# One kernel of two layers on one core: layer 1's 5x5 convolution put on pairs of image rows, with q, k, v read out of PSUM in pieces of 32 partitions

## The edit

The convolution goes by pairs of image rows: the 64 partitions of a block hold two rows of 32 pixels of one channel (before: one row of each of two channels), the columns of a matmul are 16 pairs of rows of 8 images, and 3 offsets of pairs take the place of 5 dy. A chunk is now 4 channels of each of 4 quadrants with 128 columns per matmul: 48 matmuls of 64x64 by 128 columns (before: 40 of 64x64 by 256). Bands come by 8 DMAs a chunk (4 before), 3456 bytes in each of two runs per partition (2720 before), and GpSimd's clearing of corners is gone. To bring the left and right half of an image row into one block of 64 partitions, ScalarE copies qkv out of PSUM in eight instructions of 32 partitions by 512 elements in place of one of 128 by 1024; in a Q unit relu(q) takes eight more in place of one. The mask of kv becomes eight instructions of 32 partitions, the two stores of each attention tile become eight, the pointwise blocks are made for one unit at a time, and layer 0 stores x with the left halves of 16 rows ahead of the right halves, which the last stage turns round. The diff, cut:

```diff
-BAND = 68
-TABLE = 32 * 5 * BAND
+TAPB = 72
+TAPW = 3 * TAPB
+TABLE = 2 * 32 * TAPW
...
-                    for g in range(4):
-                        rows = slice(32 * g, 32 * (g + 1))
-                        first = 29 + SIDE * (g % 2)
-                        for e in range(5):
-                            last = nc.gpsimd.tensor_copy(table[rows, :, :, first + e],
-                                                         dw[rows].rearrange("p u (y x) -> p u y x", x=5)[:, :, :, e])
+                    for row in range(2):
+                        for pair in range(3):
+                            for to in range(2):
+                                dy = 2 * (pair - 1) + row - to
+                                if abs(dy) > 2:
+                                    continue
+                                first = pair * TAPB + 58 + to
+                                for e in range(5):
+                                    last = nc.gpsimd.tensor_copy(table[:, :, row, first + 2 * e], dw[:, :, 5 * (dy + 2) + 4 - e])
                     last.then_inc(table_filled, 1)
                     pool.wait_ge(table_filled, 1)
-                    for u in range(12):
-                        pool.dma_start(io["tap_table"][u * 4 * TABLE:(u + 1) * 4 * TABLE].rearrange("(c k) -> c k", c=P),
-                                       table[:, u].rearrange("p y k -> p (y k)")).then_inc(table_out, 16)
+                    for g in range(2):
+                        for u in range(12):
+                            dst = io["tap_table"][(g * 12 + u) * 2 * TABLE:(g * 12 + u + 1) * 2 * TABLE]
+                            pool.dma_start(dst.rearrange("(r c k) -> c r k", r=2, c=64), table[64 * g:64 * (g + 1), u]).then_inc(table_out, 16)
...
-                    nc.scalar.activation(xh[m % 2][:], ys[m % 2][:], ACT.Copy).then_inc(x_evac, 1)
+                    nc.scalar.activation(by_half(xh[m % 2]), in_rows(ys[m % 2]), ACT.Copy).then_inc(x_evac, 1)
...
-                    nc.vector.tensor_tensor(xl[m % 2][:], ys[m % 2][:], xh[m % 2][:], ALU.subtract).then_inc(res_done, 1)
+                    nc.vector.tensor_tensor(by_half(xl[m % 2]), in_rows(ys[m % 2]), by_half(xh[m % 2]), ALU.subtract).then_inc(res_done, 1)
...
-        pwb = sb("w_pointwise_blocks", [P, UN, P])
-        mask = sb("head_mask", [P, VK])
+        pwb = sb("w_pointwise_blocks", [P, 2, 2, P])
+        pwc = sb("w_pointwise", [P, 2, UN, D1])
+        heads = sb("heads", [P, HPT])
+        mask = sb("block_mask", [P, BK])
         ident = sb("ident1", [P, P])
         xh, xl = [[t[:, i] for t in keep["x_pair"]] for i in range(2)]
-        raw = [sb(f"qkv1_{i}", [P, N]) for i in range(2)]
-        img = sb("rows_of_x", [P, SIDE, B, PAD])
-        tap = [sb(f"tap_band{i}", [P, 2, 2 * 5 * BAND]) for i in range(TBUF)]
-        inside = sb("band_inside", [P, 4])
-        cx = sb("conv_of_x", [P, 2, 16, B * SIDE])
-        cv = [sb(f"conv{i}", [P, N]) for i in range(2)]
-        kT = [sb(f"k_relu_t{i}", [P, NB, P]) for i in range(2)]
+        raw = [sb(f"qkv1_{i}", [P, 2, HALF]) for i in range(2)]
+        img = sb("pairs_of_rows", [P, 2, 32, B, PAIRS + 2])
+        tap = [sb(f"tap_band{i}", [P, 2, 4 * TAPW]) for i in range(TBUF)]
+        cx = sb("conv_of_x", [P, 2, 32, B * PAIRS])
+        cv = [sb(f"conv{i}", [P, 2, HALF]) for i in range(2)]
+        kT = [sb(f"k_relu_t{i}", [P, NB, P]) for i in range(KTS)]
         kTl = [sb(f"k_relu_t_back{i}", [P, NB, P]) for i in range(2)]
         vT = [sb(f"v_t{i}", [P, NB, VK]) for i in range(2)]
-        kv = sb("kv", [P, 2, B, VK])
+        kv = sb("kv_blocks", [P, B, 2, VK])
...
-                def clear_edges(m):
-
-                    pool.wait_ge(tap_in[m % TBUF], 64 * (m // TBUF + 1))
-                    edges = tap[m % TBUF][:].rearrange("p h (t k) -> p (h t) k", k=BAND)[:, :, SIDE - 2:SIDE + 2]
-                    nc.gpsimd.tensor_tensor(edges, edges, inside[:].unsqueeze(1).broadcast_to([P, 20, 4]),
-                                            ALU.mult).then_inc(tap_cut, 1)
-
                 def store_k(half, j, b):
                     n = 16 * j + 8 * half + b
                     pool.wait_ge(act_evac, act_no[("point", 3 * j, b) if half else ("turn", 3 * j, b)] + 1)
-                    pool.dma_start(io["k_scr"][half, j, b], kT[n % 2][:].rearrange("p i c -> p (i c)")).then_inc(k_stored[n % 2], 16)
+                    pool.dma_start(io["k_scr"][half, j, b], kT[n % KTS][:].rearrange("p i c -> p (i c)")).then_inc(k_stored[n % KTS], 16)
 
                 def store_att(half, j, b):
                     key = ("back", half, j, b)
                     n = back_no[key]
                     pool.wait_ge(dve_evac, dve_no[key] + 1)
-                    pool.dma_start(io["att_high"][b, :, half * HT + j, :], ah[n % 2][:]).then_inc(a_stored[n % 2], 16)
-                    pool.dma_start(io["att_low"][b, :, half * HT + j, :], al[n % 2][:]).then_inc(a_stored[n % 2], 16)
-
-                pool.wait_ge(blocks, 1)
-                for c in range(TBUF):
-                    clear_edges(c)
...
+                    for name, src in (("att_high", ah), ("att_low", al)):
+                        for q in range(4):
+                            x_half = q % 2 if half else 1 - q % 2
+                            dst = io[name][b, :, half * HT + j, x_half * HALF:(x_half + 1) * HALF]
+                            dst = dst.rearrange("(d a c) n -> a c d n" if half else "(a d c) n -> a c d n", a=2, d=2)[q // 2]
+                            rows = src[n % 2][32 * q:32 * (q + 1), :].rearrange("c (d n) -> c d n", d=2)
+                            pool.dma_start(dst, rows).then_inc(a_stored[n % 2], 16)
...
-                    c = m % CHUNKS
-                    for g in range(4):
-                        src = bass.AP(io["tap_table"].tensor, (m // CHUNKS * 4 + g) * TABLE + c * 10 * BAND,
-                                      [[1, 32], [TABLE // 2, 2], [1, 10 * BAND]])
-                        sp.dma_start(tap[m % TBUF][32 * g:32 * (g + 1)], src).then_inc(tap_in[m % TBUF], 16)
+                    u, c = m // CHUNKS, m % CHUNKS
+                    for part in range(8):
+                        g, r, row = part // 4, part // 2 % 2, 1 - part % 2
+                        table = ((g * UN + u) * 2 + row) * 2 * 32 * TAPW
+                        src = bass.AP(io["tap_table"].tensor, table + 4 * c * TAPW + 32 * r,
+                                      [[2, 16], [32 * TAPW, 2], [1, 4 * TAPW]])
+                        sp.dma_start(tap[m % TBUF][16 * part:16 * (part + 1)], src).then_inc(tap_in[m % TBUF], 16)
...
-                                                        xt[m % 2][:, t, half * HALF:(half + 1) * HALF],
+                                                        xt[m % 2][:, t, :].rearrange("p (a x n) -> p x a n", a=2, x=2)[:, half],
...
-                        last = nc.tensor.transpose(slot(key)[:, i // 4, (i % 4) * P:(i % 4 + 1) * P],
-                                                   raw[b % 2][:, i * P:(i + 1) * P], ident[:])
+                        s, t = i // 4, i % 4
+                        dst = slot(key)[:, t // 2, (t % 2) * 2 * P:(t % 2 + 1) * 2 * P]
+                        dst = dst.rearrange("p (r s g c) -> p s g r c", r=2, s=2, g=2)[:, s]
+                        last = nc.tensor.transpose(dst, raw[b % 2][:, s, t * P:(t + 1) * P], ident[:])
...
-                    pe.wait_ge(tap_cut, m + 1)
-                    bands = tap[m % TBUF][:].rearrange("p h (t k) -> p h t k", k=BAND)
-                    for il in range(2):
-                        for dy in range(5):
+                    pe.wait_ge(tap_in[m % TBUF], 128 * (m // TBUF + 1))
+                    for i in range(4):
+                        for d in range(3):
                             for g in range(2):
-                                for h in range(2):
-                                    lhsT = bands[64 * g:64 * (g + 1), h, 5 * il + dy, 0:2 * SIDE]
+                                for s in range(2):
+                                    lhsT = tap[m % TBUF][64 * g:64 * (g + 1), s, i * TAPW + d * TAPB:i * TAPW + d * TAPB + 64]
                                     last = nc.tensor.matmul(
-                                        slot(key)[64 * h:64 * (h + 1), g, il * 256:(il + 1) * 256], lhsT,
-                                        img[64 * g:64 * (g + 1), 16 * h + 2 * c + il, :, dy:dy + SIDE],
-                                        start=(dy == 0), stop=(dy == 4))
+                                        slot(key)[64 * s:64 * (s + 1), g, i * P:(i + 1) * P], lhsT,
+                                        img[64 * g:64 * (g + 1), s, 4 * c + i, :, d:d + PAIRS],
+                                        start=(d == 0), stop=(d == 2))
...
-                            last = nc.tensor.matmul(slot(key)[:, i // 4, (i % 4) * P:(i % 4 + 1) * P], src[:, i * P:(i + 1) * P],
-                                                    pwb[:, u, :], start=True, stop=True)
```

(127 more changed lines are left out.)

22 lines of the change are left out of this document (5 added, 17 removed).

## What the kernel has to compute

```python
# x: (8, 512, 32, 32); DIM = 8, HEADS = 64, INNER = 512, G = 192
qkv = jnp.einsum('oc,bchw->bohw', w_qkv, x)                     # 1536 channels
y = conv_general_dilated(qkv, w_dw, padding=[(2, 2), (2, 2)],   # 5x5, one filter
                         feature_group_count=3 * INNER)         # per channel
agg = jnp.einsum('gok,bgkhw->bgohw', w_pw, y.reshape(B, G, DIM, H, W))
qkv_ms = jnp.concatenate([qkv, agg.reshape(B, -1, H, W)], axis=1)
# per head of 8 channels: relu(q), relu(k), v with a row of ones
vk = jnp.einsum('bhdn,bhen->bhde', v1, k)
out = jnp.einsum('bhde,bhen->bhdn', vk, q)
out = out[:, :, :-1] / (out[:, :, -1:] + EPS_ATT)
out = jnp.einsum('oc,bchw->bohw', w_proj, out)                  # 512 <- 1024
# then batch norm over (0, 2, 3), and + x
```

## Where the time went without the edit

| what | value |
|---|---|
| median of 3 runs | 3861.43 us (3854.28 to 3864.59) |
| the profiled execution's own time; its span | 3863.29 us; 3861.5 us |
| TensorE matmul busy | 3420.9 us (89%) |
| VectorE busy | 2084.5 us (54%) |
| ScalarE busy | 1600.8 us (41%) |
| GpSimd busy | 1298.8 us (34%) |
| convolution matmuls (L1284) | 427.4 us busy, x7680 |
| SyncE's issue of band DMAs (L1194) | 0.90 us for two |
| transposes to and from the convolution (L1464, L1476) | 190.3 and 185.0 us busy, x96 each |
| copy of qkv to SBUF (L1368) | 98.3 us busy, x96 |

### Its profile

How to read it: one execution, slowest core, us unless ns; L and a number is a source line. 1 busy time by engine, 2 the same in 40 slices (tenths; PEclk the granted TensorE clock), 3 DMA queues, 4 the chain that set the end, 5 groups by cost and what they waited for, 6 DMA issues and landing times. The chain is left out here.

```text
span 3861.5 us, 72992 instructions
## 1 busy us (share of the span) xinstructions
PE 3420.9 (89%) x29584; PEld 2056.8 (53%) x29584; DVE 2084.5 (54%) x2899; ACT 1600.8 (41%) x1584; POOL 1298.8 (34%) x1040
## 2 busy tenths in 40 slices
PE   6999967888888888889699999999999999969991
PEld 3444424444444444445367766776667667744440
DVE  5666657787877878887222543255324633441114
ACT  4232316766666766677122332233223322311114
POOL 3010117888887878889100011001001100000001
PEclk9999978999999999999899999999999999989995
DMA  5333231112222121221687677668766786432337
GB/s 198 130 146 125 98 137 56 46 60 90 70 87 94 45 106 56 96 76 45 217 304 245 254 253 257 244 237 272 272 219 227 274 283 218 156 109 92 104 120 315
DMA packets 200300, 621.08 MB, mean 161 GB/s; under 512 B 22517, under 2 KB 78453, under 8 KB 172329
## 3 DMA queue, kind: packets, MB, share of 16 engines
q1 hardware_dynamic: 172032, 517.51, 38.6%
q0 software_dynamic: 27584, 98.57, 6.7%
q10 hardware_dynamic: 360, 0.37, 0.0%
HBM read 446.14 MB, written 169.86 MB: 160 GB/s over the span
## 5 line engine op out<-in xcount | busy, mean ns | idle before, releaser
L587 POOL TENSOR_TENSOR exp_lo<-exp 128x1024 bf16<-128x1024 f32 x512 | 1015.0, 2010 | 217.4 <-ACT exp L843 216.8
L898 DVE TENSOR_REDUCE max_parts<-ps_s 128x1 f32<-128x512 f32 x1024 | 655.2, 682 | 203.0 <-PE ps_s L678 195.9
L843 ACT ACTIVATE exp<-ps_x,score_scale 128x1024 f32<-128x1024 f32 x512 | 558.7, 1108 | 133.1 <-PE ps_x L700 124.8
L1253 PE MATMUL ps_x<-x_pair,w_qkv_high 128*128 128x512 f16 x1536 | 460.8, 382 | 32.6 <-DMA x_pair<-x_low 29.6
L678 PE MATMUL ps_s<-k_int,q_int 128*128 128x512 bf16 x1024 | 357.7, 400 | 82.0 <-DVE max_parts L898 51.6
L1284 PE MATMUL ps_x<-rows_of_x,tap_band 64*64 64x256 f32 x7680 | 427.4, 380 | 0.9 <-issue 0.9
L1476 DVE STREAM_TRANSPOSE conv<-conv_of_x 128x1024 f32<-128x1024 f32 x96 | 185.0, 1928 | 399.4 <-ACT conv_of_x L1410 397.4
L700 PE MATMUL ps_x<-q_int,k_int 128*128 128x512 bf16 x1024 | 321.7, 397 | 79.4 <-ACT x_high_stage L818 38.9
L1464 DVE STREAM_TRANSPOSE rows_of_x<-qkv 128x1024 f32<-128x1024 f32 x96 | 190.3, 1982 | 357.4 <-ACT qkv L1368 243.7
L1284 PEld LDWEIGHTS ps_x<-rows_of_x,tap_band 64*64 64x64 f32 x7680 | 318.0, 133 | 107.0 <-issue 4.7
L716 PE MATMUL ps_o<-v_int,exp 128*128 128x65 bf16 x4096 | 329.0, 196 | 40.8 <-DVE o_t L929 35.9
(11 more groups left out here) (156 smaller groups left out, 5274.3 us busy)
## 6 DMA issues: line engine op xcount, KB each, us to landing
x_pair<-x_high SPq DMA_DIRECT2D x96, 1024.0 KB, 5.1
x_pair<-x_low SPq DMA_DIRECT2D x96, 1024.0 KB, 8.1
tap_band<-tap_table_scr SPq DMA_DIRECT2D x384, 170.0 KB, 3.5
qk_scr<-qkv_stage SPq DMA_DIRECT2D x64, 512.0 KB, 2.6
k_relu_t_scr<-k_relu_t POOLq DMA_DIRECT2D x64, 512.0 KB, 7.3
k_relu_t_back<-k_relu_t_scr SPq DMA_DIRECT2D x64, 512.0 KB, 7.7
v_scr<-qkv_stage SPq DMA_DIRECT2D x32, 512.0 KB, 2.6
q_pair<-qk_scr SPq DMA_DIRECT2D x32, 512.0 KB, 4.6
```

The costliest lines, as they stand in the source:

```text
L587: nc.gpsimd.tensor_tensor(ex_lo[j][:], ex[j][:], ex[j][:].bitcast(BF16)[:, 1::2], ALU.subtract).then_inc(lo_made, 1)
L843: nc.scalar.activation(ex[j][:], flat(xslot(b, key, first)[:]), ACT.Exp, scale=keep["score_scale"][:]).then_inc(x_evac, 1)
L898: nc.vector.tensor_reduce(part[h % 2][:, u // 2, u % 2:u % 2 + 1], ps_s[u % 2][:], AX.X, ALU.max).then_inc(s_max, 1)
L1253: last = nc.tensor.matmul(slot(key)[:, half, :], wt[u % 2][:, t, :], xt[m % 2][:, t, half * HALF:(half + 1) * HALF], start=(t == 0 and i = ...
```

## Timing with the edit

New time over old: 1.1255, so slower.

The changed kernel takes 4347.81 us (median of 4 runs, 4338.12 to 4350.12), the kernel before 3863.01 in the same comparison: 1.1255 times as long, 95% interval 1.123 to 1.128. The forecast was 4020 us, with a range that ended at 4110.

The account below looks back on a forecast made before the run. In layer 1 TensorE is busy nearly throughout, but a Q unit's loop is balanced against ScalarE and VectorE. 3861 + 190 + 43 - 80 = 4014, with unit-end and clock loss 4020 us; 8 in 10 between 3930 and 4110.

Parts of the forecast that it names:

- the first mechanism: Q units of layer 1: the transpose starts 7.9 us after ScalarE's first copy, 5.9 later than before, all on the loop.
- both terms of the sum: Layer 1: ScalarE's pieces add 190 us in Q units and 43 in K units; TensorE's convolution saves 80.
- the cost of the pieces: ScalarE's reads of qkv and relu(q): 0.49 us a piece, adding 190 us in Q units and 43 in K units.
- clock and unit ends: Some loss at the ends of units and in the clock, taking the sum from 4014 to 4020 us.
- the V units hide the pieces: V units of layer 1: ScalarE's eight copies per image are hidden and add nothing.
- the convolution, 80 us saved: TensorE's 96 chunks of convolution go from 4.45 to near 3.6 us, 0.85 saved in each.
- the band side of the chunk: Convolution: weight loads and eight band DMAs hold a chunk near 3.6 us, against 2.6 by columns.
- The forecast's issue time: Convolution: eight band DMAs a chunk, issued one after another at 0.45 us each.

## Afterwards

### Why the prediction was right in its direction and wrong in its size

The forecast was 4020 us, measured were 4348. The direction and the first mechanism hold; both terms of the sum were wrong in size, the second in sign as well.

**The main cause.** ScalarE's readout of qkv in eight pieces (sixteen in a Q unit) is 342 us of the 485 lost: with that one edit undone the changed kernel took 4006 us instead of 4348. The loading of the convolution's bands by DMAs into 16 partitions each is the other part, 148 us: with the same bytes in DMAs into 32 partitions it took 4200 us. With both undone it took 3859, as the kernel before (3861), and what was left in it of the change, matmuls of 128 columns, mask, stores and orders of pixels, came out even: the stretches of the convolution were 28 us shorter than before, those of the images 18 longer.

**Right: where the pieces bite.** The forecast said that in a Q unit VectorE transposes image b only after ScalarE's last copy, that the divide stands behind it in VectorE's order, and that TensorE needs the divide's slot for the next image, so that every microsecond of copies shows; and that in a K unit outputs(b-1) waits for the slot of qkv(b). The trace has both: the transpose starts 9.61 us after the first copy instead of 1.97, and the outputs of a K unit start 4.83 us after it instead of 2.4. With one copy the image of a Q unit is back at 11.94 us.

**Mis-sized: the cost of the pieces, 233 us forecast (190 in the Q units, 43 in the K units), 342 measured.** By stretches of the two traces the image stages grew by 256 us in the Q units, 61 in the K units behind another unit and 40 in the V units and the first K unit. With the readout back in one copy, 310 of these 357 us went, and 36 of the convolution's. Three things were left out.
- A piece was taken at 0.49 us, from the spacing of two 128-partition instructions less the time of 512 elements. It is 0.60. The two reads of 1024 elements, each 1.02 us long, started 0.92 apart, so they overlapped by 0.1; the pieces do not overlap. With pieces that kept their partitions the starts were 0.49 us apart, and 0.59 where partitions changed. The Trainium skill (page "ScalarE: Activation LUTs", section "What ACT_TABLE_LOAD costs") has 93 ns of overlap for back-to-back instructions. The trace agrees where the partitions stay the same, and shows almost none where they change. Sixteen pieces are then 9.6 us instead of 7.9: 1.7 us for each of 32 images, 54 us. Eight are 4.8 instead of 4.2: 0.6 us for each of 24 images, 15 us.
- The waits cost clock. TensorE now stands still for 4 us and then 3 us in each image of a Q unit, and the next matmuls run at half the clock. In the timeline of the changed kernel, behind such a wait and 3 us later:

```profile
2216.31 1.03 PE L1259 MATMUL ps_x<-x_pair,w_qkv_high 128*128 128x512 f16 x2 [2.96 <-DVE att_t L1541]
2217.14 0.64 PE L1259 MATMUL ps_x<-x_pair,w_qkv_low 128*128 128x512 f16 x1
...
2219.36 0.38 PE L1259 MATMUL ps_x<-x_pair,w_qkv_low 128*128 128x512 f16 x1
2219.57 0.59 PE L1259 MATMUL ps_x<-x_pair,w_qkv_high 128*128 128x512 f16 x2
```

  The same matmul takes 0.64 us first (granted clock 0.50 between 2216.3 and 2218.5 us, 1.2 GHz) and 0.38 after (1.00 between 2219.4 and 2222, 2.4 GHz). Between 2211 and 2232 us the granted clock is 0.84; it was 1.00 in an image of a Q unit before. The third and later images of a Q unit take 20.9 to 22.7 us from one first copy to the next, where 11.98 plus 7.6 of copies make 19.6; the rest, 1.3 us and more, fits these slow matmuls. Against that, the first two steps of a unit grew only by 3.7 and 4.1 us, where the forecast charged every image in full. The forecast had 6 us in all for clock and unit ends.
- The forecast had the V units hide the pieces, at no cost. That failed in part: the stretches of the four V units grew by 33 us, and 20 of these went with the pieces. What made them wait there, and in the 36 us of the convolution, was not traced to single instructions.

**Wrong in sign: the convolution, 80 us saved in the forecast, 131 lost.** The step that failed is the band side of the chunk (one of the eight steps of the convolution in a unit): the forecast let weight loads and the issue of eight band DMAs, 0.45 us each, hold a chunk near 3.6 us, 0.85 less than before. The matmul side was as forecast by columns: chunks whose bands were in SBUF came every 2.62 us, so weight loads held nothing up there. The band side was taken as a matter of issue time alone. In the changed kernel what counted was how many partitions one DMA writes. With 16 partitions a DMA, the DMA engines were full at 163 GB/s in a stretch of chunks, landing took 7.0 us, a chunk 5.9; with 32 partitions and the same bytes and count of issues, 218 GB/s, 2.9 and 4.02. TensorE's waits for bands were 117.6 us in the changed kernel. Another 72.5 us were waits inside chunks, each ended within 2 us of a packet of the instruction queue, and these fell to 1.3 us with the DMAs of 32 partitions. The forecast had neither. The waits cost clock here too: the convolution's matmuls were busy for 343 us, where 96 chunks of 2.62 us make 252.

The forecast's issue time was real but came second. With DMAs of 32 partitions, and the one copy, SyncE issued most chunks' bands without a break, 4.4 us a chunk; half as many issues took the waits for bands from 82.3 to 44.2 us, but 42.7 us of waits inside chunks came in their place, and the kernel gained 7 us (3852 against 3859). With two DMAs of 128 partitions the chunk fell to 3.55 us and the kernel to 3780. The Trainium skill (page "SBUF — State Buffer", section "Door 1: The DMA port swizzle") says that a DMA reaches 4 of 16 ports of SBUF with 16 partitions, 8 with 32 and all with 128, and gives 104, 189 and 328 GB/s at 1 MiB. The order of the runs agrees. The measured rates of the bands alone, in stretches with several DMAs under way, are 140 GB/s with 16 partitions, above the page's, and 200 GB/s with 32.

**Where the convolution's gain went.** It exists, 4.39 to 2.62 us a chunk, and stays hidden while bands are late. It showed as 81 us (3861 less 3780) once one copy and 128-partition band DMAs were in. The kernels with these edits compute something else in places, so 3780 us is what the schedule gives and not a finished version: the order of rows in the blocks would have to allow such copies and DMAs.

### What to carry to other kernels

Before cutting one instruction into many to move data across partitions, count instructions and not bytes, at the full duration of the short one (0.60 us for 512 elements here, whatever the partitions), and ask what stands behind the last of them in program order. When matmuls get shorter, check that their weights still arrive: what one DMA spans in partitions was worth 148 us here, and half as many DMAs only 7, and buffers loaded ahead (three chunks here) hide that only at the start. Waits put down to `issue` in a stage full of small matmuls are worth a look at the instruction queue's packets. A stage that was balanced before pays waits twice, once in time and once in clock behind them.

### What the runs showed of the hardware that was not expected

- ScalarE's instructions of 512 elements started 0.49 us apart with the same partitions, 0.59 where first partitions changed, and took 0.58 to 0.59 us each with 32 or 64 partitions.
- One run of 3456 bytes from DRAM to SBUF had a median of 0.378 us on its DMA engine with 16 partitions and two runs each a DMA, 0.248 with 32 partitions and two runs, 0.167 with 32 and one, 0.135 with 128 and one. The kernel's time did not differ between the two forms of 32 by more than its runs scatter.
- TensorE's waits inside the chunks of convolution, with no semaphore behind them, each ended 1.2 to 1.9 us after a packet of the queue `q8 instruction`. They were 32 waits and 72.5 us in the changed kernel, 1.3 us with the bands by eight DMAs of 108 KB into 32 partitions, 42.7 with four of 216 KB into 32 (one copy in this and the next), and 38.4 with two of 432 KB into 128; the kernel before had none. That the band DMAs held the instructions up is argued from this, not tested.
